# A four-layer graph network on one core: who adds h and x in the second dense part, and what the last edge layer loads

## The chip, the cores and the metric

One core of one Trainium2 chip runs the whole program. The metric is the device time of one execution in microseconds (us). Before the change it is 2669.36 us, the median of 3 runs that lie between 2667.3 and 2671.09.

## The reference

There are 50000 nodes of 128 features and 12500 edges, sorted by their destination. Four layers follow each other, each of the form x = x + layer(relu(norm(x))):

- layer 0: attention over 4 heads and a sum over the edges, then 0.5·z + 0.7·silu(z);
- layer 1: a sum of edge features per destination, and a perceptron with two matrices;
- layer 2: a mean over a node's in-edges, one matrix (128 to 128), leaky relu;
- layer 3: attention with 4 heads to 256 features, leaky relu, then attention with one head back to 128, leaky relu. What comes out is x3 + h3 + leaky(...), where x3 is the residual stream and h3 = relu(norm(x3)).

So the last step needs the sum x3 + h3, both for the nodes without in-edges and for those with them. All is in fp32.

## The kernel before

Nodes without in-edges need no edges at all, so the kernel has a dense path for all 50000 nodes and an edge path for the 12500 rows that belong to edges (100 tiles of 125 edges; row 0 of a tile of 126 carries the running sum of a destination that began in the tile before). A unit of the edge path is 4 tiles, so there are 25 units. A group of the dense path is 512 nodes, so there are 98 groups. The tables t2, t3, t4 in memory hold the node rows first and then the edge rows.

Three blocks run one after the other:

1. `dense_first` beside the edge flows p0, q0, l01;
2. `dense_second` (tiles named db_) beside `layer2` (l2), `project_third` (p3), an attention softmax q3, and `layer3_first` (l3). The edge flows stand one behind another;
3. `gather_last` (g4), a softmax q4 and `layer3_second` (l4), with no dense part beside them.

In a block each engine runs one list of instructions, in order. The list is merged from the flows: `PLAN` gives each flow a start, a period and a place for each stage, `paced` (line 312) yields a stage of unit u at start + u·period + place, and the engine's flows are merged by that number. The plan fixes only the order on an engine; the waits on semaphores fix the time. All numbers of a flow's plan are changed at once when it is planned anew.

What the change touches:

- `dense_second`, line 669: GpSimd takes the power -0.5 of the variances (`rstd`, line 721, 128x4) and adds `db_xh` = `db_h` + `db_x` (`xh`, line 726, 128x512). ScalarE makes h in `norm`. VectorE takes statistics (412), `var` (793), `shift` (72), two leaky relus (84; `c1` of 128x1024 and `l4` of 128x512) and the last sum `final` (815), which reads `db_xh`. TensorE transposes h (`tr`, 766), multiplies (`mm3`, 773) and multiplies back (`mm4`, 95 and 99). The load of the next x waits until `xh` of four groups ago has read its buffer.
- `layer2`, line 1796: GpSimd gathers rows by four indirect DMAs per unit (1856). VectorE makes x3 (1949), the statistics with a Newton root in 13 small steps (412, 1365 to 1370), and the sum `l_xh` = x3 + h3 (1965), which SyncE stores in `dst_rows` (`keep_xh`).
- `layer3_second`, line 2320: SyncE loads per unit the rows `l_go` of t4 and `l_xh` of `dst_rows`, in three buffers each. VectorE makes `l_ma` (2413) and `l_mb` (2420), TensorE sums them in `l_pz`, ScalarE copies `l_y`, VectorE applies leaky relu (84) and adds `l_out` = `l_xh` + `l_l` (2433). GpSimd scatters `l_out` by four indirect DMAs (2352). `l_out` has two buffers, so a sum waits until the scatters of two units ago have landed.
- `gather_last`, line 2290: VectorE clears row 0 of the load tiles (2300) and GpSimd gathers 100 tiles (2308).

Of the kernel before, what the change touches and what calls it, by code (L numbers as in the profile page):

```python
# [30 lines left out]
D = 128  # L31
# [76 lines left out]
def load_weights(nc, ctx, a):  # L108
# [30 lines left out]
    with ExitStack() as tmp:  # L139
# [161 lines left out]
}  # L301
# [367 lines left out]
def dense_second(nc, w, e, t3_dram, t4_dram, out_dram):  # L669
# [46 lines left out]
    @fl.on("gpsimd")  # L716
    def _(pool):
        def rstd(u):
            pool.wait_ge(var_ready, u + 1)
            past(pool, h_ready, u + 1 - NQ)  # L720
            pool.tensor_tensor(at(RS, u)[:, :], at(VE, u)[:, :], w.half[:, 0:TG], ALU.pow).then_inc(rstd_ready, 1)  # L721

        def xh(u):
            pool.wait_ge(h_ready, u + 1)
            past(pool, out_ready, u + 1 - len(XH))
            pool.tensor_tensor(at(XH, u)[:, :, :], at(H, u)[:, :, :], at(X, u)[:, :, :], ALU.add).then_inc(xh_ready, 1)  # L726

        yield from paced(groups, plan, [(rstd, "rstd"), (xh, "xh")])

# [54 lines left out]
    def _(dve):  # L784
# [1011 lines left out]
def layer2(nc, w, e, t2, t3):  # L1796
# [67 lines left out]
    def _(act):  # L1864
# [63 lines left out]
    def _(dve):  # L1928
# [390 lines left out]

def layer3_second(nc, w, e, t4, src4, sm, out_dram, loads, zeroed, ready):  # L2320

    fl = Flow(nc, "l4")
    plan = PLAN["l4"]
    units, N = e.units, e.nodes
    GO, XH = loads
    MA, MB, Y, L, OUT = (fl.sb(n, [Q, TG, D], 2) for n in ("ma", "mb", "y", "l", "out"))
    PZ = fl.ps("pz", [Q, 2, TG, D], 2)
    own_loaded, xh_loaded, scattered = fl.sems("own_loaded", 3), fl.sems("xh_loaded", 3), fl.sems("scattered", 2)
    ma_ready, mb_ready, z_done, c_ready, y_ready, l_ready, out_ready = (fl.sem(n) for n in (
        "ma_ready", "mb_ready", "z_done", "c_ready", "y_ready", "l_ready", "out_ready"))  # L2330
# [79 lines left out]
    def _(dve):  # L2410
# [6 lines left out]
        def mb(u):  # L2417
# [19 lines left out]
        yield from paced(units, plan, [(mb, "mb"), (ma, "ma"), (leaky, "leaky"), (final, "final")])  # L2437

# [3 lines left out]
def sparse_and_dense(nc, ctx, w, e, a, tables, out_dram):  # L2442
# [17 lines left out]
    with ExitStack() as held:  # L2460
# [52 lines left out]
```

## Time and profile before

| what | value |
|---|---|
| median of 3 runs | 2669.36 us |
| the profiled execution, its time | 2675.3 us |
| its span | 2673.6 us |
| PE, DVE, ACT, POOL busy | 80%, 71%, 59%, 64% of the span |
| block 2 | from about 1190 to 2310 us |
| block 3 | from about 2310 us to the end |

PE is TensorE's matmuls, PEld its weight loads, DVE is VectorE, ACT ScalarE, POOL GpSimd, SP SyncE. An instruction's start is counted from the start of the span. "Busy" of a pipelined matmul ends where a model puts it. An engine's idle time is put down to what ended it.

### The profile page before, as it was taken

The numbers are of one execution on the slowest core, as the hardware profiler recorded it, in microseconds if no ns is written. First come the engines' busy times: TensorE is split into PE (matmuls) and PEld (weight loads), VectorE is DVE, ScalarE is ACT, GpSimd is POOL, SyncE is SP. The second block draws the span as 40 slices with busy tenths as digits, with TensorE's granted clock in tenths as the row PEclk, the third lists the DMA queues.
The fourth block names the chain that finished last, engine by engine and source line by source line (L and its number), as shares of the span: only waits on it lengthen the run. The fifth ranks groups of instructions, "written<-read, shape, count | busy, mean of one in ns | idle before, by whom it ended". The sixth has DMA issues, their size and how long they took to land. (4 is left out here: it accounts for less than half of the span.)

```text
span 2673.6 us, 42425 instructions
## 1 busy us (share of the span) xinstructions
PE 2146.0 (80%) x12041; PEld 1501.2 (56%) x12041; DVE 1907.8 (71%) x5068; ACT 1564.1 (59%) x3752; POOL 1714.2 (64%) x1387
## 2 busy tenths in 40 slices
PE   3599999997799899968889799986799999400575
PEld 2466666665566566645666477764466666200453
DVE  5699999989888787947999776669766665300532
ACT  0588888876668687746767677764455554100121
POOL 0888888858888888437776788823332220377387
PEclk9799999997899999988989999998799999755555
DMA  1344455443555454445666466642334443211142
GB/s 26 91 149 151 154 152 162 152 105 63 115 129 157 126 149 138 148 122 151 211 211 206 157 189 181 180 144 82 109 121 129 140 131 123 69 42 40 51 120 80
DMA packets 232923, 344.37 MB, mean 129 GB/s; under 512 B 68279, under 2 KB 86224, under 8 KB 232691
## 3 DMA queue, kind: packets, MB, share of 16 engines
q1 hardware_dynamic: 178291, 303.36, 36.8%
q0 software_dynamic: 54400, 38.30, 7.1%
q8 instruction: 99, 1.62, 0.3%
q14 instruction: 133, 1.09, 0.1%
HBM read 161.91 MB, written 179.95 MB: 128 GB/s over the span
## 5 line engine op out<-in xcount | busy, mean ns | idle before, releaser
L721 POOL TENSOR_TENSOR db_rs<-db_ve,half 128x4 f32<-128x4 f32 x98 | 150.2, 1533 | 370.2 <-DVE db_ve L793 369.2
L78 ACT ACTIVATE da_h<-da_x,da_nm,da_rs 128x128 f32<-128x128 f32 x784 | 322.3, 490 | 71.5 <-DVE da_nm L72 71.1
L482 POOL TENSOR_TENSOR da_rs<-da_ve,half 128x4 f32<-128x4 f32 x294 | 313.6, 1078 | 66.1 <-DVE da_ve L615 63.2
L99 PE MATMUL db_pa<-w,db_c1t 128*128 128x130 f32 x1568 | 242.2, 300 | 0.0
L412 DVE BATCH_NORM_STATS2 da_st<-da_x 128x6 f32<-128x256 f32 x588 | 222.8, 420 | 7.8 <-DMA da_x<-in_x_dram 5.5
L563 PE MATMUL da_p<-ident,da_h 128*128 128x128 f32 x1176 | 172.6, 286 | 67.1 <-DVE da_x L650 40.8
L773 PE MATMUL db_pa<-db_ht,w 128*128 128x512 f32 x392 | 203.8, 645 | 18.3 <-ACT db_ht L741 18.3
L99 PEld LDWEIGHTS db_pa<-w,db_c1t 128*128 128x128 f32 x1568 | 203.1, 201 | 25.6 <-issue 3.8
L2308 POOL DMA_INDIRECT src<-t,e_at x100 | 121.2, 1212 | 135.6 <-POOLq L401 99.6
L516 ACT ACTIVATE da_ht<-da_p 128x512 f32<-128x512 f32 x294 | 168.6, 595 | 42.7 <-PE da_p L563 40.6
L563 PEld LDWEIGHTS da_p<-ident,da_h 128*128 128x128 f32 x1176 | 142.0, 148 | 86.8 <-DVE da_h L66 39.5
L84 DVE SCALAR_TENSOR_TENSOR db_c1t<-db_c1z 128x1024 f32<-128x1024 f32 x98 | 130.9, 1336 | 73.5 <-ACT db_c1z L748 73.4
L2352 POOL DMA_INDIRECT out_dram<-l_out,e_row x100 | 126.6, 1266 | 73.4 <-issue 73.1
L78 ACT ACTIVATE db_h<-db_x,db_nm,db_rs 128x128 f32<-128x128 f32 x392 | 161.0, 490 | 15.5 <-DVE db_nm L72 15.5
L2026 POOL DMA_INDIRECT p_xs<-t,e_at x100 | 143.3, 1433 | 27.8 <-issue 27.8
L494 POOL DMA_INDIRECT e_at<-pos,e_src x100 | 133.1, 1331 | 38.0 <-issue 36.8
L726 POOL TENSOR_TENSOR db_xh<-db_h,db_x 128x512 f32<-128x512 f32 x98 | 141.2, 1441 | 17.3 <-ACT db_h L78 16.5
L1856 POOL DMA_INDIRECT l_hs<-t,e_at x100 | 134.0, 1340 | 26.0 <-issue 25.1
L487 POOL DMA_INDIRECT pos<-e_place,e_row x100 | 126.5, 1265 | 35.9 <-issue 35.2
L1429 POOL DMA_INDIRECT p_xs<-in_x_dram,e_src x100 | 132.1, 1321 | 26.3 <-issue 26.1
L1429 POOL DMA_INDIRECT p_xd<-in_x_dram,e_dst x100 | 123.7, 1237 | 28.2 <-issue 26.8
L1133 PE MATMUL q_pin<-ident,logits 126*100 126x126 f32 x26 | 4.1, 290 | 168.2 <-DMA src<-t,e_at 166.1
(334 smaller groups left out, 5978.8 us busy)
## 6 DMA issues: line engine op xcount, KB each, us to landing
t<-db_g SPq DMA_DIRECT2D x97, 260.0 KB
da_x<-in_x_dram SPq DMA_DIRECT2D x98, 256.0 KB, 3.2
db_x<-t SPq DMA_DIRECT2D x98, 256.0 KB
t<-da_h SPq DMA_DIRECT2D x97, 256.0 KB, 3.5
t<-da_x SPq DMA_DIRECT2D x97, 256.0 KB
out_dram<-db_out SPq DMA_DIRECT2D x97, 256.0 KB
l_x<-dst_rows SPq DMA_DIRECT2D x50, 224.0 KB
third<-p_vs SPq DMA_DIRECT2D x25, 448.0 KB
```

The costliest lines, as they stand in the source:

```text
L78: last = act.activation(out[:, j, :], x[:, j, :], ACT.Relu, bias=nm[:, j:j + 1], scale=rs[:, j:j + 1])
L99: last = pe.matmul(pa[:, j, 0:D + 2], ct[:, c, j, :], w.w4[:, c, :], start=False, stop=j % 2 == 1 and c == w.C3 - 1)
L412: last = dve.bn_stats(st[:, h, :], x[:, 2 * h:2 * h + 2, :].rearrange("p b n -> p n b"))
L482: pool.tensor_tensor(at(RS, u)[:, :], at(VE, u)[:, :], w.half[:, 0:TG], ALU.pow).then_inc(rstd_ready[k], 1)
L516: act.activation(at(HT[k], u)[:, :, :], PS[k][:, :, :], ACT.Relu if k == 1 else ACT.Copy)\
L563: last = pe.transpose(PS[k][:, j, :], at(H[k], u)[:, j, :], w.ident[:, :])
L721: pool.tensor_tensor(at(RS, u)[:, :], at(VE, u)[:, :], w.half[:, 0:TG], ALU.pow).then_inc(rstd_ready, 1)
L726: pool.tensor_tensor(at(XH, u)[:, :, :], at(H, u)[:, :, :], at(X, u)[:, :, :], ALU.add).then_inc(xh_ready, 1)
L773: last = pe.matmul(pa[:, c, :], w.w3[:, c * P:(c + 1) * P], at(HT, u)[:, :, :].rearrange("p t n -> p (t n)"), start=True, stop=True)
L1429: pool.indirect_dma_start(out=at(tiles, u)[1:Q, j, :], out_offset=None, in_=x_dram, in_offset=bass.IndirectOffsetOnAxis(ap=rows[:, t:t + 1 ...
L1856: pool.indirect_dma_start(out=at(HS, u)[1:Q, j, :], out_offset=None, in_=t2, in_offset=bass.IndirectOffsetOnAxis(ap=e.at[:, t:t + 1], axis ...
L2026: pool.indirect_dma_start(out=at(XS, u)[1:Q, j, :], out_offset=None, in_=t3, in_offset=bass.IndirectOffsetOnAxis(ap=e.at[:, t:t + 1], axis ...
```

## The change

The sum of h and x in `dense_second` is made by VectorE in place of GpSimd. `layer2` no longer makes and stores x3 + h3; the last edge layer loads the rows of x3 (from t3) and of h3 and adds them itself, on VectorE. The plans of all flows of block 2 and of l4 are new, which changes the order of stages on every engine. Core of the diff:

```diff
 # PLAN (start, period, places), all of block 2 and l4
-    "dense_second": (40.8, 8.72, {
-        "load": 1.11, "stats": 0.00, "var": 2.35, "rstd": 14.28, "shift": 9.61, "norm": 10.52, "xh": 32.79,
-        "tr": 17.39, "turn": 17.73, "mm3": 20.78, "c1z": 21.36, "c1": 28.98, "mm4": 31.50, "g": 31.99, "l4": 47.43,
-        "final": 50.95, "keep4": 69.40, "keep": 74.92,}),
+    "dense_second": (24.9, 9.53, {
+        "load": 0.00, "stats": 1.29, "var": 4.00, "rstd": 19.27, "shift": 9.24, "norm": 9.96, "xh": 25.05,
+        "tr": 17.26, "turn": 17.00, "mm3": 20.64, "c1z": 22.78, "c1": 28.94, "mm4": 33.24, "g": 33.14, "l4": 41.35,
+        "final": 56.00, "keep4": 46.00, "keep": 73.02,}),
-    "l2": (25.6, 8.73, {
...
+    "l2": (2.7, 9.52, {
...
-    "p3": (307.0, 8.74, {
...
+    "p3": (310.2, 9.52, {
...
-    "q3": (556.79, 0.8, 2.0),
-    "l3": (685.5, 11.98, {
...
+    "q3": (585.16, 0.8, 2.0),
+    "l3": (714.1, 11.10, {
...
-    "l4": (282.8, 10.36, {
...
+    "l4": (333.9, 8.78, {
...
+        "xh": 14.74, "leaky": 17.81, "final": 18.14, "sc0": 10.33, "sc1": 11.86, "sc2": 13.59, "sc3": 17.41,}),
 # dense_second: gpsimd
-        def xh(u):
-            pool.wait_ge(h_ready, u + 1)
-            past(pool, out_ready, u + 1 - len(XH))
-            pool.tensor_tensor(at(XH, u)[:, :, :], at(H, u)[:, :, :], at(X, u)[:, :, :], ALU.add).then_inc(xh_ready, 1)
-
-        yield from paced(groups, plan, [(rstd, "rstd"), (xh, "xh")])
+        yield from paced(groups, plan, [(rstd, "rstd")])
 # dense_second: vector
+        def xh(u):
+            dve.wait_ge(h_ready, u + 1)
+            past(dve, out_ready, u + 1 - len(XH))
+            dve.tensor_tensor(at(XH, u)[:, :, :], at(H, u)[:, :, :], at(X, u)[:, :, :], ALU.add).then_inc(xh_ready, 1)
 # layer2: sync, scalar, vector
-        def keep_xh(u):
-            sp.wait_ge(xh_ready, u + 1)
-            move(sp, own_rows(e.x, 0, e, u), at(XH, u)[1:Q], at(xh_stored, u))
-            past(act, xh_ready, u + 1 - 2)
-            past(dve, xh_ready, u + 1 - 2)
+            past(dve, h3_ready, u + 1 - 2)
-        def xh(u):
-            dve.wait_ge(h3_ready, u + 1)
-            past(dve, at(xh_stored, u), 32 * (u // 2))
-            dve.tensor_tensor(at(XH, u)[:, :, :], at(X3, u)[:, :, :], at(H3, u)[:, :, :], ALU.add).then_inc(xh_ready, 1)
 # layer3_second: sync, vector
-            move(sp, at(XH, u)[1:Q], own_rows(e.x, 0, e, u), at(xh_loaded, u))
+            move(sp, at(X3, u)[1:Q], own_rows(t3, N, e, u), at(rows_loaded, u))
+            move(sp, at(H3, u)[1:Q], own_rows(e.h3, 0, e, u), at(rows_loaded, u))
+        def xh(u):
+            dve.wait_ge(at(rows_loaded, u), 4 * turns(rows_loaded, u))
+            dve.tensor_tensor(at(X3, u)[:, :, :], at(X3, u)[:, :, :], at(H3, u)[:, :, :], ALU.add).then_inc(xh_ready, 1)
-            dve.wait_ge(at(xh_loaded, u), 2 * turns(xh_loaded, u))
-            dve.tensor_tensor(at(OUT, u)[:, :, :], at(XH, u)[:, :, :], at(L, u)[:, :, :], ALU.add).then_inc(out_ready, 1)
+            dve.wait_ge(xh_ready, u + 1)
+            dve.tensor_tensor(at(OUT, u)[:, :, :], at(X3, u)[:, :, :], at(L, u)[:, :, :], ALU.add).then_inc(out_ready, 1)
```

## Rows read from the trace of the kernel before

**Rows 1.** The page, busy time, share of the span and instructions of each engine.

```profile
PE 2146.0 (80%) x12041; PEld 1501.2 (56%) x12041; DVE 1907.8 (71%) x5068; ACT 1564.1 (59%) x3752; POOL 1714.2 (64%) x1387
```

**Rows 2.** Stretches: length, PE, PEld, DVE, ACT, POOL busy, clock, DMA share, GB/s.

```profile
1250.00:1300.00 50.00, 47.14 (x289) 32.01 (x288) 48.10 (x132) 38.68 (x104) 39.97 (x29) 1.00 0.66 195
1300.00:1350.00 50.00, 43.23 (x249) 29.68 (x250) 48.48 (x123) 35.15 (x92) 40.08 (x29) 0.94 0.68 207
...
1600.00:1650.00 50.00, 48.34 (x293) 37.22 (x293) 33.71 (x111) 36.41 (x82) 42.07 (x32) 0.97 0.63 185
...
1800.00:1850.00 50.00, 31.99 (x150) 20.55 (x149) 48.93 (x88) 21.26 (x42) 16.50 (x11) 0.89 0.26 83
...
2000.00:2050.00 50.00, 49.99 (x285) 33.43 (x284) 33.95 (x43) 27.04 (x66) 15.11 (x10) 1.00 0.39 126
```

**Rows 3.** Timeline of DVE beside l2: start, us, engine, line, operation.

```profile
1247.30 0.68 DVE L1965 TENSOR_TENSOR l_xh<-l_x,l_h 126x512 f32<-126x512 f32 x1
...
1257.48 2.65 DVE L1965 TENSOR_TENSOR l_xh<-l_x,l_h 126x512 f32<-126x512 f32 x1
...
1345.54 2.65 DVE L1965 TENSOR_TENSOR l_xh<-l_x,l_h 126x512 f32<-126x512 f32 x1
1348.11 0.68 DVE L84 SCALAR_TENSOR_TENSOR l_l<-l_z 126x512 f32<-126x512 f32 x1
1348.71 0.68 DVE L815 TENSOR_TENSOR db_out<-db_xh,db_l 128x512 f32<-128x512 f32 x1
...
1356.55 2.66 DVE L1965 TENSOR_TENSOR l_xh<-l_x,l_h 126x512 f32<-126x512 f32 x1
...
1474.35 1.04 DVE L1965 TENSOR_TENSOR l_xh<-l_x,l_h 126x512 f32<-126x512 f32 x1
```

**Rows 4.** Timeline of POOL beside l2, idle time before in brackets.

```profile
1345.04 1.28 POOL L1856 DMA_INDIRECT l_hs<-t,e_at  x1 [0.23 <-issue]
1346.35 1.28 POOL L726 TENSOR_TENSOR db_xh<-db_h,db_x 128x512 f32<-128x512 f32 x1
1347.81 1.47 POOL L1856 DMA_INDIRECT l_hs<-t,e_at  x1 [0.18 <-issue]
1349.59 1.49 POOL L1856 DMA_INDIRECT l_hs<-t,e_at  x1 [0.30 <-issue]
1351.38 1.21 POOL L1856 DMA_INDIRECT l_hs<-t,e_at  x1 [0.30 <-issue]
1353.84 1.99 POOL L721 TENSOR_TENSOR db_rs<-db_ve,half 128x4 f32<-128x4 f32 x1 [1.25 <-DVE db_ve L793]
```

**Rows 5.** Timeline of PE between l2 and p3, dense groups alone.

```profile
1492.24 0.63 PE L766 MATMUL db_pa<-ident,db_h 128*128 128x128 f32 x4 [0.78 <-ACT db_g L756]
1493.56 1.98 PE L773 MATMUL db_pa<-db_ht,w 128*128 128x512 f32 x4 [0.69 <-ACT db_ht L741]
...
1498.93 0.63 PE L766 MATMUL db_pa<-ident,db_h 128*128 128x128 f32 x4 [0.79 <-ACT db_g L756]
```

**Rows 6.** Timeline of DVE beside the softmax q3.

```profile
1798.88 2.25 DVE L1194 TENSOR_TENSOR q_far<-q_own,e_penr 100x984 f32<-100x984 f32 x1
...
1802.98 1.17 DVE L1194 TENSOR_TENSOR q_far<-q_own,e_penr 100x968 f32<-100x968 f32 x1
...
1847.08 1.61 DVE L1194 TENSOR_TENSOR q_far<-q_b,e_penr 100x372 f32<-100x372 f32 x1
```

**Rows 7.** Groups by line in block 3: busy, mean ns, idle before and its releaser.

```profile
L2352 POOL DMA_INDIRECT out_dram<-l_out,e_row x100 | 126.6, 1266 | 73.4 <-issue 73.1 <-DVE l_out L2433 0.3
...
L2433 DVE TENSOR_TENSOR l_out<-l_xh,l_l 126x512 f32<-126x512 f32 x25 | 17.4, 696 | 78.9 <-DMA out_dram<-l_out,e_row 78.9
```

**Rows 8.** Timeline of block 3, POOL and DVE in one unit of l4.

```profile
2582.86 1.19 POOL L2352 DMA_INDIRECT out_dram<-l_out,e_row  x1 [0.30 <-issue]
...
2584.24 0.68 DVE L2420 TENSOR_TENSOR l_mb<-l_go,sm_own 126x512 f32<-126x512 f32 x1
2584.36 1.62 POOL L2352 DMA_INDIRECT out_dram<-l_out,e_row  x1 [0.32 <-issue]
```

More of the change, by code:

```diff
@@ L817, in _ @@
         yield from paced(groups, plan, [
-            (stats, "stats"), (var, "var"), (shift, "shift"), (c1, "c1"), (l4, "l4"), (final, "final")])
+            (stats, "stats"), (var, "var"), (shift, "shift"), (c1, "c1"), (xh, "xh"), (l4, "l4"), (final, "final")])
     return fl
@@ L1802, in layer2 @@
     HO, X2 = fl.sb("ho", [Q, TG, D], 3), fl.sb("x2", [Q, TG, D], 3)
-    HM, Z2, L2, X3, H3, XH = (fl.sb(n, [Q, TG, D], 2) for n in ("hm", "z2", "l2", "x3", "h3", "xh"))
+    HM, Z2, L2, X3, H3 = (fl.sb(n, [Q, TG, D], 2) for n in ("hm", "z2", "l2", "x3", "h3"))
     AT = fl.sb("at", [P, TG, Q], 2)
@@ L1809, in layer2 @@
     PC = fl.ps("pc", [1, 4 * D], 1)[0]
-    got, own_loaded, x2_loaded, x3_stored, h3_stored, xh_stored = (fl.sems(n, k) for n, k in (
-        ("got", 5), ("own_loaded", 3), ("x2_loaded", 3), ("x3_stored", 2), ("h3_stored", 2), ("xh_stored", 2)))
+    got, own_loaded, x2_loaded, x3_stored, h3_stored = (fl.sems(n, k) for n, k in (
+        ("got", 5), ("own_loaded", 3), ("x2_loaded", 3), ("x3_stored", 2), ("h3_stored", 2)))
     (dve_step, zeroed, hm_ready, agg_done, c_done, c_ready, at_ready, mm_done, z2_ready, l2_ready, x3_ready, rs_ready,
-     nm_ready, h3_ready, xh_ready) = (fl.sem(n) for n in (
+     nm_ready, h3_ready) = (fl.sem(n) for n in (
          "dve_step", "zeroed", "hm_ready", "agg_done", "c_done", "c_ready", "at_ready", "mm_done", "z2_ready",
-         "l2_ready", "x3_ready", "rs_ready", "nm_ready", "h3_ready", "xh_ready"))
+         "l2_ready", "x3_ready", "rs_ready", "nm_ready", "h3_ready"))
     @fl.on("sync")
@@ L1833, in keep_h @@
             move(sp, own_rows(e.h3, 0, e, u), at(H3, u)[1:Q], at(h3_stored, u))
-        def keep_xh(u):
-            sp.wait_ge(xh_ready, u + 1)
-            move(sp, own_rows(e.x, 0, e, u), at(XH, u)[1:Q], at(xh_stored, u))
         yield plan[0]
         sp.wait_ge(zeroed, 1)
-        yield from paced(units, plan, [(load_h, "load_h"), (load_x, "load_x"), (keep_x, "keep_x"), (keep_h, "keep_h"),
-                                       (keep_xh, "keep_xh")])
+        yield from paced(units, plan, [(load_h, "load_h"), (load_x, "load_x"), (keep_x, "keep_x"), (keep_h, "keep_h")])
     @fl.on("gpsimd")
@@ L1960, in nm @@
             layer_shift(dve, at(NM, u), moments(at(ST, u))[:, :, 1], at(RS, u)).then_inc(nm_ready, 1)
-        def xh(u):
-            dve.wait_ge(h3_ready, u + 1)
-            past(dve, at(xh_stored, u), 32 * (u // 2))
-            dve.tensor_tensor(at(XH, u)[:, :, :], at(X3, u)[:, :, :], at(H3, u)[:, :, :], ALU.add).then_inc(xh_ready, 1)
-        yield from paced(units, plan, [(z2, "z2"), (l2, "l2"), (x3, "x3"), (bn, "bn"), (nm, "nm"), (xh, "xh")])
+        yield from paced(units, plan, [(z2, "z2"), (l2, "l2"), (x3, "x3"), (bn, "bn"), (nm, "nm")])
     def over(eng):
@@ L1972, in over @@
             eng.wait_ge(h3_stored[s], 32 * len(range(s, units, 2)))
-            eng.wait_ge(xh_stored[s], 32 * len(range(s, units, 2)))
     fl.over = over
@@ L2317, in gather_last, with layer3_second @@
     return fl.given_back()
-def layer3_second(nc, w, e, t4, src4, sm, out_dram, loads, zeroed, ready):
+def layer3_second(nc, w, e, t3, t4, src4, sm, out_dram, loads, zeroed, ready):
     fl = Flow(nc, "l4")
@@ L2324, in layer3_second @@
     units, N = e.units, e.nodes
-    GO, XH = loads
+    GO, X3, H3 = loads
     MA, MB, Y, L, OUT = (fl.sb(n, [Q, TG, D], 2) for n in ("ma", "mb", "y", "l", "out"))
     PZ = fl.ps("pz", [Q, 2, TG, D], 2)
-    own_loaded, xh_loaded, scattered = fl.sems("own_loaded", 3), fl.sems("xh_loaded", 3), fl.sems("scattered", 2)
-    ma_ready, mb_ready, z_done, c_ready, y_ready, l_ready, out_ready = (fl.sem(n) for n in (
-        "ma_ready", "mb_ready", "z_done", "c_ready", "y_ready", "l_ready", "out_ready"))
+    own_loaded, rows_loaded, scattered = fl.sems("own_loaded", 3), fl.sems("rows_loaded", 3), fl.sems("scattered", 2)
+    ma_ready, mb_ready, z_done, c_ready, y_ready, l_ready, xh_ready, out_ready = (fl.sem(n) for n in (
+        "ma_ready", "mb_ready", "z_done", "c_ready", "y_ready", "l_ready", "xh_ready", "out_ready"))
     @fl.on("sync")
@@ L2430, in final @@
             dve.wait_ge(l_ready, u + 1)
-            dve.wait_ge(at(xh_loaded, u), 2 * turns(xh_loaded, u))
+            dve.wait_ge(xh_ready, u + 1)
             past(dve, at(scattered, u), 16 * TG * (u // 2))
-            dve.tensor_tensor(at(OUT, u)[:, :, :], at(XH, u)[:, :, :], at(L, u)[:, :, :], ALU.add).then_inc(out_ready, 1)
+            dve.tensor_tensor(at(OUT, u)[:, :, :], at(X3, u)[:, :, :], at(L, u)[:, :, :], ALU.add).then_inc(out_ready, 1)
         yield plan[0]
         ready(dve)
-        yield from paced(units, plan, [(mb, "mb"), (ma, "ma"), (leaky, "leaky"), (final, "final")])
+        yield from paced(units, plan, [(mb, "mb"), (ma, "ma"), (xh, "xh"), (leaky, "leaky"), (final, "final")])
     return fl.given_back()
@@ L2471, in sparse_and_dense @@
         loads = tuple([held.enter_context(nc.sbuf_tensor(f"l4_{n}{s}", [Q, TG, width], F32)) for s in range(3)]
-                      for n, width in (("go", D + 2), ("xh", D)))
-        g4 = gather_last(nc, w, e, t4, src4, loads[0] + loads[1])
+                      for n, width in (("go", D + 2), ("x3", D), ("h3", D)))
+        g4 = gather_last(nc, w, e, t4, src4, loads[0] + loads[1] + loads[2])
         q4 = edge_softmax(nc, w, e, "q4", 1, src4[:, :, D:D + 1], logits[:, :, 0:1], logits[:, :, 1:2], 0.0, sm, True, g4.over)
-        l4 = layer3_second(nc, w, e, t4, src4, sm, out_dram, loads, g4.zeroed, q4.over)
+        l4 = layer3_second(nc, w, e, t3, t4, src4, sm, out_dram, loads, g4.zeroed, q4.over)
         run(nc, [g4, q4, l4])
```

8 lines of the change are left out of this document (4 added, 4 removed), and 17 rows, old and new, of the table PLAN.

## The prediction, made before the changed kernel was run

> **What bounds the kernel now.** The page's shares [rows 1] name no bound: TensorE is busy 80%, VectorE 71%. I therefore read block 2 by stretches [rows 2], because the changed sum runs beside four different edge flows. Beside l2 (1300 to 1350 us) VectorE is busy 48.5 of 50 us, TensorE 43.2 at a granted clock of 0.94. Beside p3 TensorE is busy 48.3 of 50. Beside q3 VectorE 48.9 of 50. Beside l3 TensorE 49.99 of 50. So VectorE is the bound beside l2 and q3, TensorE beside p3 and l3, and one edit will have four answers.
>
> Next I read the timeline of VectorE beside l2 [rows 3]. The sum l_xh takes 0.68 us at 1247.30 but 2.65 us at 1345.54, and the step of the loop, from one l_xh to the next, is 1356.55 - 1345.54 = 11.01 us. GpSimd's timeline [rows 4] has the reason: db_xh, 1.28 us long, lies at 1346.35, inside that l_xh, and a gather ends just ahead of it. The two engines exclude each other there: VectorE is held 1.97 us for 1.28 us of GpSimd's work (2.65 - 0.68). From the l_xh at 1257.48 to the one at 1474.35 there are 20 steps in 216.9 us, 10.84 each; in most of them l_xh is long.
>
> **The change beside l2.** VectorE now: 11.01 us a step. Removed: l_xh, from 1345.54 to the next instruction at 1348.11, 2.57 us. Added: db_xh on VectorE, 128x512 with two SBUF inputs, like db_out, 0.68 us long; back to back such sums begin 0.60 us apart (1348.11 to 1348.71). Sum: 11.01 - 2.57 + 0.60 = 9.04 us. That one sum leaves and one comes is even; the gain is the hold of 1.97 us.
>
> What is late next? TensorE. A step holds 26 matmuls of a dense group (4 + 4 + 18) and 32 of a unit of l2 (24 + 8), 58 in all. At a granted clock of 1.00, 289 matmuls were busy 47.14 us (1250 to 1300, rows 2), so 58 take 9.46 us. That is above 9.04, so TensorE takes over, and not all of the 1.97 comes back. Beside p3, where TensorE already bounds, it is busy 97%, which would make 9.46 / 0.967 = 9.8; busy time is modelled and somewhat long, so I take 9.6, between 9.46 and 9.8. GpSimd's own list is 1.51 + 1.65 + 1.79 + 1.51 + 2.2 = 8.7 us without db_xh (four gathers, the power, with their gaps, rows 4), below it. Twenty steps at 9.6 are 192 us: 25 us less. Bounds: at 9.04, 181 us, 36 less; at 10.1, 202 us, 15 less. SyncE loses the store of l_xh, 250 KB a unit, which nobody waits for.
>
> The rule in the Trainium skill, "SBUF — State Buffer", section "Who interferes with whom", is that a VectorE instruction with two SBUF inputs and a GpSimd instruction that reads SBUF shut each other out for a whole instruction. The trace agrees that it happens, but not on the size: by the rule one db_xh would hold VectorE at most its own 1.28 us, the row shows 1.97. By 1.28 the VectorE step would be 9.73 instead of 9.04, and the gain of 20 steps some 22 us.
>
> **Beside p3.** TensorE is at 97% [rows 2]. VectorE is busy 34 of 50 us, so 0.60 us a group is hidden; without that cover it costs 30 x 0.60 = 18 us. The order on TensorE is new, its work is not. I take -1 us, from -6 (its idle 3% of 285 us, with two thirds regained) to +4.
>
> **Beside q3.** VectorE bounds, and here its own work grows: db_xh is added and nothing of l2 goes. By the plans' starts q3 runs beside (685.5 - 556.8) / 8.72 = 14.8 groups before and (714.1 - 585.2) / 9.53 = 13.5 after. Added 13.5 x 0.60 = 8 us; one group and a third less, 1.3 x 3.2 = 4 us less (3.2 is VectorE's dense work of a group as an estimate: `c1`, of double size, 1.2, `l4` and `final` 0.60 each, 0.8 for the statistics and the small ones); the holds that go: q_far took 2.25 us against 1.17 for nearly the same size; five instructions up to 1850 us are longer by about 1.0, the first and last of them shown [rows 6], and I take eight over the whole of q3, 8 us. Together -4, from -12 to +4.
>
> **Beside l3.** TensorE is full, VectorE busy 34 of 50: 0.60 us a group is hidden. But more groups are left for this stretch: q3 has 1.3 fewer, and the start of l3 lies at group (714.1 - 24.9) / 9.53 = 72.3 against (685.5 - 40.8) / 8.72 = 73.9. 1.6 groups more at TensorE's cost of one, 6.69 us from one transpose to the next less its waits of 0.79 and 0.69 [rows 5], so 5.2, are +8 us. The same 1.6 groups less, where 1.3 are counted, give 0.3 x 6.7 = 2 us back in the lead-ins: -2.
>
> **Block 3.** GpSimd bounds: its 100 scatters take 1266 ns in the mean with 0.30 us between them, and VectorE waits 78.9 us for their landing ahead of l_out [rows 7]. The new sum has 0.6 us of VectorE ahead of l_mb in every unit; that idle time is its cover (78.9 / 25 = 3.2 us a unit), else 25 x 0.60 = 15 us. The order stays the same otherwise: final, ma, the sum, mb, leaky. Queued behind the sum's wait for its rows are mb and leaky; the rows were loaded about two units earlier. The price is elsewhere: a scatter that begins in a VectorE sum takes 1.62 instead of 1.19 us [rows 8], and VectorE's run of four becomes a run of five. None more: 0. One more each unit: 25 x 0.43 = 11. I take the middle, +5. SyncE has two more loads a unit, but its list has nothing else. Three more row clears on VectorE lie beside the 100 gathers, in which VectorE has nothing else to do: nothing.
>
> The skill's same page and section infers that descriptor generation of GpSimd's DMAs is not held up by such sums, as it needs the write interface. Here 1.62 against 1.19 us speaks against it. By that rule the term of block 3 would be 0 instead of +5.
>
> **Sum.** -25 - 1 - 4 + 8 - 2 + 5 = -19 us on an execution of 2675.3 us (span 2673.6): 2656. The median of the three runs is 6 us below that execution, and the difference is applied to it: 2669.4 - 19 = 2650.
>
> **The rivals.**
>
> (a) VectorE, not TensorE, stays the bound beside l2. For it: the busy time of pipelined matmuls is modelled, and the granted clock is 0.94 now, so a denser TensorE would run faster. Against: the stretch at clock 1.00 gives 9.46. Then 9.04 a step, -36, and block 3 at 0: -36 - 1 - 4 + 6 = -35, 2634 us.
>
> (b) The collisions do not go but change partner. The new sum also reads two SBUF inputs, and gathers and the power stay on GpSimd; of the 2.65 us of l_xh, 0.81 passed before db_xh began, while the gather of 1345.04 ran, which is 0.1 more than the whole sum needs alone. For it too: scatters and VectorE sums do stretch each other [rows 8]. Against: l_l and db_out are 0.68 us although gathers run beside them [rows 3, 4]. If each of four gathers costs 0.3 us (the largest stretch of a gather, 1.49 against 1.21, rows 4), a step is 10.2, 13 us are gained, block 3 costs 11: -13 - 1 - 4 + 6 + 11 = -1, 2668 us: no change.
>
> (c) The other side: TensorE waits beside l3. In the new order VectorE has `xh` and `final` ahead of `c1`, and `mm4` waits for `c1`; before, `c1` came ahead of `final`. TensorE is full there, so each wait counts in full. If both (0.60 + 0.60) show in each of 26 groups, +31 us: 2650 + 31 = 2681, slower. It decides from 19 / 26 = 0.73 us a group. Against: VectorE has 16 of 50 us free, and groups are two deep in buffers.
>
> (d) That the sum is still made on GpSimd or stored cannot be: both stages are gone from the lists.
>
> **How the numbers follow.** Forecast 0.57, (a) 0.20, (b) 0.13, (c) 0.10. The likeliest is 2650, its own range 2636 to 2662 (-33 to -7: the bounds -36 and -15 beside l2 with part of the others). For 8 in 10 the range reaches into (a) and (b): 2626 to 2669. What can be told from no change is 0.2%, 5.3 us: faster is below 2664. That is nearly all of the forecast (0.56), all of (a) and a little of (b) (0.02): 0.78. Within: 0.01 + 0.10 of (b) + 0.01 of (c), 0.12. Slower: 0.01 + 0.09, 0.10.
>
> **What would show it.** Beside l2 no VectorE sum above 0.75 us in the steady stretch, a step of 9.6 us, VectorE idle waiting for TensorE's l_px, TensorE at 94% or more with a clock near 1.00. (a) would show a step of 9.0 with VectorE full. (b) would show sums of 1 us and more beside gathers. Beside q3 about the same length; beside l3 TensorE at 99% and a stretch longer by some 8 us; (c) would show TensorE idle ahead of mm4 with c1 as releaser. In block 3 scatters of 1266 to 1370 ns in the mean. The prediction is wrong if the step beside l2 stays above 10.3, or if TensorE beside l3 is below 97% busy.

## The result and the profile after

The kernel after takes 2630.31 us in the median of four executions (2623.82 to 2636.45), the kernel before 2669.07 beside it (2667.3 to 2671.09). The ratio is 0.9851, with a 95% interval of 0.9834 to 0.9868: 39 us less, where I had predicted 19 less. The profiled execution of after took 2629.5 us with a span of 2627.8; that of before had a span of 2673.6, so the two traces differ by 45.8 us, 7 more than the medians, because the profiled execution of before lies 6 us above its median.

The stretches beside l2, of the kernel after. Columns: stretch, its length, busy time and instructions of TensorE, its weight loads, VectorE, ScalarE and GpSimd, granted clock, DMA share, GB/s.

```profile
1250.00:1300.00 50.00, 50.00 (x306) 33.70 (x305) 46.18 (x147) 40.80 (x113) 39.17 (x27) 1.00 0.70 214
1300.00:1350.00 50.00, 50.00 (x309) 34.07 (x308) 45.70 (x145) 39.14 (x108) 40.82 (x27) 1.00 0.72 219
1350.00:1400.00 50.00, 50.00 (x310) 34.10 (x309) 45.93 (x150) 40.59 (x112) 40.47 (x28) 1.00 0.72 219
```

TensorE has no idle time left, where it was busy 47.1 and 43.2 of 50 us in [rows 2]. VectorE's timeline there shows why it could fill up (columns: start, duration, engine, line, operation, output and inputs, shapes, and in brackets the idle time before it with its releaser):

```profile
1335.53 0.68 DVE L804 TENSOR_TENSOR db_xh<-db_h,db_x 128x512 f32<-128x512 f32 x1
1336.13 0.69 DVE L84 SCALAR_TENSOR_TENSOR l_l<-l_z 126x512 f32<-126x512 f32 x1
1336.73 0.69 DVE L815 TENSOR_TENSOR db_out<-db_xh,db_l 128x512 f32<-128x512 f32 x1
1337.33 0.69 DVE L1943 TENSOR_TENSOR l_x<-l_x,l_l 126x512 f32<-126x512 f32 x1
...
1340.40 0.69 DVE L84 SCALAR_TENSOR_TENSOR db_l<-db_g 128x512 f32<-128x512 f32 x1 [0.35 <-ACT db_g L751]
...
1345.11 0.68 DVE L804 TENSOR_TENSOR db_xh<-db_h,db_x 128x512 f32<-128x512 f32 x1
```

No sum is long any more (2.65 us in [rows 3]); the new db_xh takes 0.68 us. The step, from db_xh to db_xh, is 1345.11 - 1335.53 = 9.58 us here and 9.51 in most steps, and VectorE waits 0.35 us for db_g, behind TensorE. What remains of the meeting of the two engines is on GpSimd, in the same microseconds:

```profile
1334.60 1.21 POOL L1851 DMA_INDIRECT l_hs<-t,e_at  x1 [0.30 <-issue]
1336.12 2.99 POOL L1851 DMA_INDIRECT l_hs<-t,e_at  x1 [0.30 <-issue]
...
1341.26 1.04 POOL L721 TENSOR_TENSOR db_rs<-db_ve,half 128x4 f32<-128x4 f32 x1 [0.63 <-DVE db_ve L788]
...
1345.62 3.09 POOL L1851 DMA_INDIRECT l_hs<-t,e_at  x1 [0.31 <-issue]
```

One gather a step takes 3 us instead of 1.21. It lies beside VectorE's row of instructions with two 512-wide inputs, of which db_xh is one. GpSimd still waits for db_ve afterwards, so this costs nothing. From the page (line, operation, count, busy us and mean ns, idle time before it):

```profile
PE 2131.8 (81%) x12041; PEld 1495.2 (57%) x12041; DVE 1878.1 (71%) x5169; ACT 1560.3 (59%) x3752; POOL 1568.2 (60%) x1289
...
L721 POOL TENSOR_TENSOR db_rs<-db_ve,half 128x4 f32<-128x4 f32 x98 | 129.7, 1324 | 510.7 <-DVE db_ve L788 510.4
...
L2341 POOL DMA_INDIRECT out_dram<-l_out,e_row x100 | 130.0, 1300 | 73.5 <-issue 71.6
L1851 POOL DMA_INDIRECT l_hs<-t,e_at x100 | 156.1, 1561 | 28.6 <-issue 28.6
```

The shares say as little as in [rows 1]. What says much is a ledger by landmarks: the start of the first and the last instruction of each edge flow in both traces, and beside it how many groups of the second dense part lie between two landmarks, counted by the starts of db_c1t (with a fraction for the one under way).

| from, to | before us | after us | difference | predicted | groups before, after |
|---|---|---|---|---|---|
| start of the program to first l_pc of l2 | 1209.0 | 1204.6 | -4.4 | 0 | |
| first to last l_pc of l2 | 254.3 | 230.3 | -24.0 | -25 | 21.1, 22.2 |
| last l_pc to first `third` store of p3 | 74.6 | 55.7 | -18.9 | -2 | 9.4, 7.5 |
| first to last `third` store (p3) | 237.7 | 238.4 | +0.7 | -1 | 24.1, 24.2 |
| last of these to first l_pv (q3) | 171.9 | 163.1 | -8.8 | -4 | 18.3, 17.3 |
| first to last l_pv (l3) | 351.5 | 356.8 | +5.3 | +8 | 24.1, 25.9 |
| last l_pv to first l_ma (g4, q4) | 202.8 | 203.5 | +0.7 | 0 | |
| first l_ma to the end (block 3) | 171.8 | 175.4 | +3.6 | +5 | |

Of the first row, 2.3 us lie ahead of block 2, where nothing was changed, and between e8, e9 and e12 below, which do not differ there, this row varies from 1202.0 to 1206.8 us. Most of the surplus lies in one row: the way from l2 to p3, 17 of the 27 us by which the traces differ more than predicted; q3 has 5, the first row 4 and l3 3. Two things had to be found out: what made that way short, and whether beside l2 it is really the engine of db_xh that made the gain. Both edits of the code and the lists of due times were changed together, so the first experiments take them apart.

### The profile page after: what moved, and what is told of

It is laid out like the page before. It is cut to its first block and busy times, and to the rows that moved or that the text cites. A ratio compares the mean times of both kernels' runs of the same rounds, so it can differ in the third digit from the quotient of the medians.

```text
span 2627.8 us, 42406 instructions
## 1 busy us (share of the span) xinstructions
PE 2131.8 (81%) x12041; PEld 1495.2 (57%) x12041; DVE 1878.1 (71%) x5169; ACT 1560.3 (59%) x3752; POOL 1568.2 (60%) x1289
## 5 line engine op out<-in xcount | busy, mean ns | idle before, releaser
L721 POOL TENSOR_TENSOR db_rs<-db_ve,half 128x4 f32<-128x4 f32 x98 | 129.7, 1324 | 510.7 <-DVE db_ve L788 510.4
L99 PE MATMUL db_pa<-w,db_c1t 128*128 128x130 f32 x1568 | 235.6, 294 | 0.0
L99 PEld LDWEIGHTS db_pa<-w,db_c1t 128*128 128x128 f32 x1568 | 197.2, 196 | 24.6 <-issue 1.6
L1851 POOL DMA_INDIRECT l_hs<-t,e_at x100 | 156.1, 1561 | 28.6 <-issue 28.6
L1429 POOL DMA_INDIRECT p_xs<-in_x_dram,e_src x100 | 132.7, 1327 | 26.4 <-issue 25.9
L2014 POOL DMA_INDIRECT p_xs<-t,e_at x100 | 129.3, 1293 | 28.0 <-issue 28.0
L84 DVE SCALAR_TENSOR_TENSOR db_c1t<-db_c1z 128x1024 f32<-128x1024 f32 x98 | 120.1, 1225 | 32.4 <-ACT db_c1z L743 31.0
L751 ACT ACTIVATE db_g<-db_pa 128x520 f32<-128x520 f32 x98 | 59.2, 604 | 134.1 <-PE db_pa L99 134.1
```

Of the source, the lines that this page charges most:

```text
L99: last = pe.matmul(pa[:, j, 0:D + 2], ct[:, c, j, :], w.w4[:, c, :], start=False, stop=j % 2 == 1 and c == w.C3 - 1)
L1429: pool.indirect_dma_start(out=at(tiles, u)[1:Q, j, :], out_offset=None, in_=x_dram, in_offset=bass.IndirectOffsetOnAxis(ap=rows[:, t:t + 1 ...
L1851: pool.indirect_dma_start(out=at(HS, u)[1:Q, j, :], out_offset=None, in_=t2, in_offset=bass.IndirectOffsetOnAxis(ap=e.at[:, t:t + 1], axis ...
```

## The experiments

Theory 1: the hold of VectorE by GpSimd's db_xh is what beside l2 cost, and the way to p3 is as long as the lists place dense groups in it. Rivals: beside l2 the gain is only one sum less; the way to p3 was long because p3 waits for the stored sum. The first four expectations put this way, or "drain", at near 40 us before and 32 after. Neither is the ledger's row, which has 74.6 and 55.7 us; read them as "as before" and "as after".

**e1_old_lists.** Both edits of the code, with the lists of the kernel before.

```diff
 PLAN = {  # everything as in the kernel before, and
     "l4": (282.8, 10.36, {
+        "xh": 10.76,
```

> Both edits of the code, with the starts and due times (so the order on every engine) of the kernel before; only the new sum of block 3 gets a due time there. Theory 1, the shorter drain between l2 and p3 comes from the new order: the step beside l2 is 9.5 to 9.7 us, the way from the last l_pc to the first store of p3 stays near 40 us, and the time is 2669 - 24 (l2) + 4 (block 3) - 4 (q3) = 2645 us. Theory 2, it comes from the stored sum that p3 no longer waits for: that way is 32 to 33 us here too, and the time is about 2630 to 2637 us.

Measured: 2686.96 us (ratio 1.006, 1.0041 to 1.008): slower than before. Neither theory had this. The step beside l2 is not 9.6 but 11.5 us (db_xh at 1309.60 and at 1321.13), 11.0 in the mean of its steps. VectorE's waits there (1260 to 1440 us; total, times, longest), and then one step of VectorE's and of SyncE's timeline:

```profile
DVE db_st L413 <- DMA db_x<-t: 32.5, 16, 3.4
```

```profile
1309.60 0.67 DVE L805 TENSOR_TENSOR db_xh<-db_h,db_x 128x512 f32<-128x512 f32 x1
...
1310.31 0.32 SPq L701 DMA_DIRECT2D db_x<-t  x1
...
1314.10 0.76 DVE L413 BATCH_NORM_STATS2 db_st<-db_x 128x6 f32<-128x256 f32 x2 [2.01 <-DMA db_x<-t]
```

VectorE waits 2 us in each step for a load that its own db_xh has let go. The load of group u+4 needs the buffer of group u, which is free when xh(u) has read it (four buffers, `past(sp, xh_ready, u + 1 - NS)`). In the old list xh is due at 32.79 and the statistics of group u+4 at 4 x 8.72 + 0.00 = 34.88, 2.1 us later; from the end of db_xh to the start of db_st pass 3.8 us. On GpSimd the same due time did no harm, because GpSimd's list ran ahead of VectorE's: in the kernel before, 13.3 us pass from the end of db_xh to these statistics. Moved to VectorE, the stage stands in one row with the instruction that waits for its load. The new list has it at 25.05 and the statistics at 4 x 9.53 + 1.29 = 39.4: 14 us for the flight. The gain beside l2 is gone by this wait (255.6 us from first to last l_pc, 254.3 before); what makes e1 slower than before is the way to p3 (80.6 us), q3 (177.3) and block 3. So the due time of xh is a part of this change that I had passed over.

**e2_move_undone.** The kernel after, with `xh` back on GpSimd at the same due time.

```diff
-        yield from paced(groups, plan, [(rstd, "rstd")])
+        yield from paced(groups, plan, [(rstd, "rstd"), (xh, "xh")])   # on gpsimd, and gone from vector
```

> The kernel after with db_xh back on GpSimd, everything else as after. Theory 1, the gain beside l2 is the hold of VectorE by db_xh: VectorE's step is 9.04 - 0.60 + 1.97 = 10.4 us, a db_xh of GpSimd makes a VectorE sum long, and with 24 steps the time is 2630 + 24 x 0.9 = 2652 us; the drain stays at 32 us. Rival, the gain is that one sum of VectorE is gone (l_xh), and the hold finds idle time now: step 9.5 as in after, time 2628 to 2634 us.

Measured: 2783.06 us (ratio 1.042, 1.0402 to 1.0439). Neither: every stretch from l2 to q3 is longer, l2 by 29 us (259.4), the way to p3 by 25 (81.1), p3 by 85 (323.0 instead of 238.4 from its first to its last store), q3 by 13. The page of this kernel has the reason:

```profile
L727 POOL TENSOR_TENSOR db_xh<-db_h,db_x 128x512 f32<-128x512 f32 x98 | 134.4, 1372 | 584.4 <-DVE db_out L816 565.3
```

At 25.05 GpSimd, whose list runs ahead, comes to db_xh before VectorE's `final` of four groups earlier has freed the buffer; it waits 565 us in all for db_out, with the gathers behind it. In l2's steady steps no VectorE sum is long in this kernel. The db_xh meets l_x there, and it is db_xh that takes 1.57 us instead of 1.28 (GpSimd's timeline, then VectorE's):

```profile
1301.57 1.57 POOL L727 TENSOR_TENSOR db_xh<-db_h,db_x 128x512 f32<-128x512 f32 x1 [1.50 <-DVE db_out L816]
```

```profile
1301.34 0.69 DVE L1944 TENSOR_TENSOR l_x<-l_x,l_l 126x512 f32<-126x512 f32 x1
```

So e1 and e2 say the same from both sides: the place in the list belongs to the engine. As tests of what the hold costs both are spoilt, and e5 to e7 repeat them, and e3, with a due time that fits.

**e3_move_only** and **e4_drop_only.** The kernel before with one edit each: db_xh on VectorE, or l_xh and its store gone.

```diff
 # e3: dense_second
-        yield from paced(groups, plan, [(rstd, "rstd"), (xh, "xh")])
+        yield from paced(groups, plan, [(rstd, "rstd")])               # xh in vector's list
 # e4: layer2; layer3_second adds the two loaded rows itself, as in the kernel after
-                                       (keep_xh, "keep_xh")])
-        yield from paced(units, plan, [(z2, "z2"), (l2, "l2"), (x3, "x3"), (bn, "bn"), (nm, "nm"), (xh, "xh")])
+        yield from paced(units, plan, [(z2, "z2"), (l2, "l2"), (x3, "x3"), (bn, "bn"), (nm, "nm")])
```

> The kernel before with db_xh moved from GpSimd to VectorE; the sum l_xh, its store and the order stay. Theory 1, the hold is the gain: VectorE's step is 11.01 - 1.97 + 0.60 = 9.64 us, 20 steps give 27 us, the drain stays near 40 us: 2669 - 25 - 4 = 2640 to 2645 us. Rival, a VectorE with one sum more gains nothing: the step stays near 11, 2669 us or more.

Measured: 2689.3 us (1.0064, 1.0043 to 1.0086), as e1: VectorE waits 22.9 us in 16 steps for db_x. Theory 1's 2640 to 2645 was wrong for the same reason. Yet nothing but the engine differs here from the kernel before, and the hold is gone (1260 to 1440 us; 2506 ns in the mean before); the wait for the load has taken its place:

```profile
L1966 DVE TENSOR_TENSOR l_xh<-l_x,l_h 126x512 f32<-126x512 f32 x16 | 10.8, 678 | 0.0
```

> The kernel before without l_xh and its store (the last edge layer adds its two rows), db_xh stays on GpSimd, order as before. Theory 1: db_xh of GpSimd meets the next sum of VectorE instead, step 11.01 - 0.60 = 10.4 us, 12 us less beside l2, drain near 40 us, block 3 +4: 2659 us. Theory 2, the store was what p3 waited for: 8 us less on top, 2651 us. Rival, the collision goes with l_xh: step 9.5, 2645 us.

Measured: 2657.32 us (0.9945, 0.9926 to 0.9964); theory 1 had 2659. From first to last l_pc 240.6 us, 13.7 less than before (12 expected). The way to p3 is 68.3 us with 9.3 groups, 6 less than before, so p3 did not wait for the store to the extent of the 19 us. In the kernel before, GpSimd comes to p3's first instruction without any wait for a store, straight from the dense part's db_xh:

```profile
1492.73 1.60 POOL L726 TENSOR_TENSOR db_xh<-db_h,db_x 128x512 f32<-128x512 f32 x1
1494.28 1.93 POOL L2018 MEMSET p_xs<- 1x512 f32 x4
```

VectorE's groups by line, 1260 to 1440 us, of e4 (count, busy us, mean ns):

```profile
L84 DVE SCALAR_TENSOR_TENSOR l_l<-l_z 126x512 f32<-126x512 f32 x17 | 43.2, 2540 | 0.6
...
L816 DVE TENSOR_TENSOR db_out<-db_xh,db_l 128x512 f32<-128x512 f32 x17 | 11.5, 679 | 0.0
```

l_xh is gone, and now l_l, 0.68 us long in [rows 3], takes 2.54. It reads l_z twice (`in0=z`, `in1=z`), and it is held as the sum of two tensors was: the hold has passed to the next 512-wide instruction beside GpSimd's db_xh.

**e5_old_lists_xh_earlier.** e1 with one number changed.

```diff
-        ... "norm": 10.52, "xh": 32.79,
+        ... "norm": 10.52, "xh": 24.07,
```

> As e1 (both edits of the code, lists of the kernel before), with one due time changed: the new VectorE stage xh of the second dense part is due at 24.07 instead of 32.79, one group earlier. Theory: in e1 VectorE waits about 2 us a step for db_x, because the load of group u+4 is let go by the xh of group u, and in VectorE's list that xh stands just one load's flight ahead of the statistics of group u+4. One group earlier leaves 8.7 us more for the flight: no such wait, a step of 9.5 to 9.7 beside l2, and 2669 - 24 (l2) - 4 (q3) + 4 (block 3) = 2645 us; the way from the last l_pc to the first store of p3 stays at 70 to 80 us with 10 or 11 groups in it, if the number of dense groups there is what makes it long. Rival: the order of the whole lists is what e1 lacks, the stage's place alone gives little: 2675 us or more.

Measured: 2640.22 us (0.9878, 0.9862 to 0.9895), 47 us less than e1 by one due time, and 10 more than the kernel after (7 by the ratios to the kernel before). The wait for db_x is gone, TensorE is full (the stretch beside l2 of e5):

```profile
1300.00:1350.00 50.00, 50.00 (x313) 34.22 (x312) 45.91 (x148) 41.13 (x113) 39.48 (x27) 1.00 0.75 224
```

From first to last l_pc 224.2 us, less even than after; the way to p3 is 65.2 us with 9.1 groups. The new lists as a whole are not needed for the gain beside l2; they bring the rest.

**e6_move_only_xh_earlier.** e3 with the same number changed.

> As e3 (only db_xh moved to VectorE, l_xh and its store kept, old lists), with the stage xh due one group earlier, at 24.07. If the hold of VectorE by GpSimd's db_xh is the whole gain and e3 lost it to the late load, VectorE's step is 11.01 - 1.97 + 0.60 = 9.6 us, from first to last l_pc 230 to 235 us, and the time 2641 to 2648 us. Rival: with l_xh kept VectorE has 0.6 us a step more than in e5 and is the bound again; then from first to last l_pc 12 us more than in e5.

Measured: 2644.62 us (0.9898, 0.9878 to 0.9918; two executions). From first to last l_pc 227.4 us: 27 less than before, although l_xh and its store are still there, and only 3 more than e5, not 12. VectorE is at 48.1 of 50, TensorE at 49.5:

```profile
1300.00:1350.00 50.00, 49.49 (x306) 33.79 (x306) 48.10 (x152) 40.49 (x109) 43.79 (x27) 1.00 0.83 247
```

The move alone brings the whole gain beside l2; dropping the stored sum brings almost nothing on top, since TensorE is by then the bound.

**e7_move_undone_xh_later.** e2 with `"xh": 25.05` made 34.58.

> As e2 (the kernel after with db_xh back on GpSimd), with the stage due one group later, at 34.58, so that GpSimd doesn't stand waiting for the out buffer's `final` (there db_xh waited 565 us for db_out in all, 85 us of it showing beside p3). Theory: what is left is the price of the engine alone, as in the kernel with the sum dropped only: from first to last l_pc 240 us instead of 230, p3 at 238 again, time 2640 to 2652 us. Rival, GpSimd's list is not the trouble in e2 and the stretch beside p3 stays over 300 us: 2750 us or more.

Measured: 2648.98 us (0.9916, 0.9894 to 0.9938), p3 at 235.0 us. By theory 1: 19 us above the kernel after (17 by the ratios) for the engine and the due time that goes with it. From first to last l_pc 237.3 us instead of 230.3; the way to p3 is 64.3 us, with 8.2 groups. The hold has moved to a third partner (groups by line, 1260 to 1440 us, of e7):

```profile
L84 DVE SCALAR_TENSOR_TENSOR db_l<-db_g 128x512 f32<-128x512 f32 x18 | 39.1, 2170 | 0.0
...
L84 DVE SCALAR_TENSOR_TENSOR l_l<-l_z 126x512 f32<-126x512 f32 x18 | 12.4, 692 | 0.0
```

**e8_later_starts** and **e11_all_start_earlier.** The kernel after with p3, q3 and l3 two groups (19.06 us) later, or earlier. e8:

```diff
-    "p3": (310.2, 9.52, {   "q3": (585.16, 0.8, 2.0),   "l3": (714.1, 11.10, {
+    "p3": (329.26, 9.52, {  "q3": (604.22, 0.8, 2.0),   "l3": (733.16, 11.10, {
```

> The kernel after with the starts of p3, q3 and l3 19.06 us later (two groups of the second dense part), nothing else. Theory 1, the way from the last l_pc to the first store of p3 is as long as the dense groups that the lists place in it: two more groups, 2 x 6.7 = 13 us longer (56 to 69 us, 9 groups), and two less beside l3, 2 x 5.2 = 10 us less there, time 2633 us. Theory 2, it is the drain of l2 and its stores, the groups find room: the way stays at 56 us, the time falls by up to 10 us to 2620.

> The kernel after with the starts of p3, q3 and l3 19.06 us earlier: two dense groups fewer between the last l_pc and the first store of p3, two more beside l3. If that way goes on following its number of groups at 7.2 us each, it is 56 - 14 = 41 us with 5.5 groups, l3 10 us longer, time 2626 us. Rival: with so few groups the drain of l2 itself (its last stores, then gathers, then a unit of p3) sets the length, at about 50 us, and the time is 2634 us or more.

Measured: e8 2633.71 us (0.9857, 0.9825 to 0.9889), e11 2640.58 (0.9887, 0.9845 to 0.9928), two executions each, 2626.96 and 2640.47, 2631.44 and 2649.72: the times cannot tell them apart, the traces can. e8 has 9.6 groups between the last l_pc and the first store of p3, and the way is 69.1 us, 13.4 longer than in after, as theory 1 has it; that it fits to the microsecond is luck, as the unchanged kernel gives 55.7 and 58.7 us (e12), so a group costs 5 to 6.4 us here. e11 has 5.6 groups, and the way is 56.5 us, not 41: the rival. Its floor shows in the waits of GpSimd (1433 to 1490 us of e11), against the same instruction's place in the kernel after and in e8:

```profile
POOL p_xs L2007 <- DMA dst_rows<-l_h: 17.3, 1, 17.3
```

```profile
1454.69 1.91 POOL L2006 MEMSET p_xs<- 1x512 f32 x4 [0.63 <-DMA dst_rows<-l_h]
```

```profile
1468.77 1.91 POOL L2007 MEMSET p_xs<- 1x512 f32 x4
```

p3 begins with this clearing. In e11 it stands 17.3 us in wait for the last store of l2, in after 0.63 us, in e8 not at all: there the list brings it late. The kernel after sits at the knee, at 56 to 59 us: as few groups as the drain allows. Fewer are only moved to l3 (366.7 us instead of 356.8).

**e9_l3_starts_earlier** and **e10_l3_starts_later.** The kernel after with the start of l3 alone at 704.57, or at 733.16.

> The kernel after with the start of l3 alone 9.53 us earlier: one group of the second dense part moves from the stretch of q3 to that of l3. Beside l3 a group costs 5.2 us. Theory 1, in q3 it costs what the stretch shows in the mean, 163.1 us by 17.3 groups, 9.4 us: then 4 us less, 2626 us. Theory 2, it costs only VectorE's own work of a group, 3.2 + 0.6 = 3.8 us as in my prediction: then 1 us more, 2632 us. Read from the trace: the stretch of q3 154 or 159 us, that of l3 362.

> The kernel after with the start of l3 alone 19.06 us later: two groups more beside q3, two fewer beside l3. Theory 1 (9.4 us a group in q3): the stretch from the last store of p3 to the first l_pv 182 us, that of l3 346, time 2639 us. Theory 2 (3.8 us): 171 and 346 us, time 2628 us.

Measured: e9 2629.08 us (0.9853, 0.9834 to 0.9871), e10 2634.89 (0.9865, 0.9846 to 0.9885; two executions). The stretch of q3 is 161.6 us with 16.2 groups (e9), 163 with 17.3 (after), 174.8 with 19.3 (e10): 1.3 us a group from e9 to after, 6.2 from after to e10, with a granted clock of 0.76 in the middle of q3 in all three. Neither 9.4 nor 3.8 is the price; what makes the two differ, no run shows. Beside l3 it is as it was worked out: 361.5, 356.8, 347.2 us with 26.9, 25.9, 23.9 groups, 4.7 and 4.8 a group.

**e12_after_again.** The kernel after, unchanged.

> The kernel after once more, unchanged, beside the others: 2624 to 2636 us, the stretches within 3 us of those of its first trace, but for q3, where the two traces of e8 and of after differ by 7.5 us at an equal number of groups and other granted clocks (0.76 to 0.92 against 0.88 to 0.93): if the clock made that difference, this trace shows 155 to 163 us in line with its clock there.

Measured: 2630.4 us (0.9845, 0.9829 to 0.9862). All stretches within 3.4 us of the first trace, the way to p3 58.7 us with 7.7 groups. q3 is at 162.9 us. The stretches of q3 in e12, both traces having 17.4 groups there:

```profile
1729.00:1779.00 50.00, 33.91 (x160) 21.00 (x159) 37.48 (x67) 24.29 (x49) 7.87 (x6) 0.91 0.28 95
1779.00:1829.00 50.00, 37.99 (x152) 23.47 (x150) 45.28 (x101) 20.33 (x41) 5.72 (x5) 0.76 0.24 80
1829.00:1892.00 63.00, 47.62 (x219) 30.59 (x220) 48.12 (x94) 33.57 (x65) 13.01 (x13) 0.89 0.38 118
```

and in e11:

```profile
1728.50:1778.00 49.50, 33.32 (x171) 21.67 (x169) 37.28 (x66) 23.29 (x46) 7.49 (x5) 0.93 0.29 96
1778.00:1828.00 50.00, 36.48 (x166) 22.14 (x166) 47.92 (x110) 26.12 (x51) 6.35 (x6) 0.90 0.29 96
1828.00:1884.00 56.00, 43.17 (x198) 27.81 (x198) 46.41 (x88) 28.36 (x57) 13.65 (x13) 0.88 0.42 128
```

The number to read is the granted clock in the middle row, a mean over the two levels of 1.2 and 2.4 GHz. Where it is 0.76, 152 matmuls are busy 37.99 us; at 0.90, 166 take 36.48. After and e12 are on the first side with 163 us, e8 and e11 on the second with 155.6 us each. Between these four the 7.5 us go with the clock; that it causes them isn't shown, and e7, with db_xh on GpSimd, has 0.90 in the middle and still takes 162.6 us. What decides which of the two a kernel gets, no run here shows.

## Why the prediction was right or wrong

**Beside l2: right.** Predicted -25 by a step of 9.6 with TensorE as the next bound; measured -24.0, step 9.58, TensorE 50.00 of 50 at a clock of 1.00. That the hold was the cause is shown in two halves. With only the engine changed (e3) it is gone, and with the due time fitted as well (e6 against before) the stretch is 27 us shorter; changed back (e7 against after) it is 7 us longer and the hold is there again. Not tried was the kernel before with the new due time on GpSimd; e2 shows that such a place can spare VectorE the hold, but at the price of GpSimd's wait. The rival that only one sum less counts has 14 us (e4), but these do not come on top of the 27: with db_xh moved, TensorE bounds. Rival (a) fell: VectorE is free for 4 us in 50, and the step did not reach 9.04. Rival (b) fell as a time: collisions did change partner, from db_xh and l_xh to a gather of 3 us beside four sums, but it is the gather that stretches, and GpSimd has room. In e4 and e7, with db_xh on GpSimd, the hold did change partner, to l_l and db_l.

**The failed step: the lead-ins, "-2".** I took the groups missing before l3 (1.6), took away those missing in q3 (1.3), and priced the remainder of 0.3. Missing before l3 are 72.93 - 71.15 = 1.8, in q3 1.0, both near. But the stretch of l2 holds 1.1 more, in part since the dense part starts earlier against l2 (its first db_c1t 22.0 us behind the first l_pc, 26.5 before), and these came without an excess over the forecast beside l2; no run varied them alone. So the way from l2 to p3 has 1.9 fewer, not 0.3. The lists say it: from `a3` of the last unit of l2, which makes the last l_pc, to `store` of the first unit of p3 are 344.03 - 251.26 = 92.8 us, 10.6 groups of 8.72, before, and 344.63 - 260.73 = 83.9, 8.8 groups of 9.53, after: 1.8 fewer. I had compared two starts where a count between each pair of landmarks was wanted. At the slope of e8 against after, 13.4 us for 2.1 groups, 1.9 groups are 12 us (10 by e8 against e12). The other 7 of the 19, a term that the prediction did not have at all: with about 9.3 groups the way is 74.6 us before, 68.3 in e4, 68.8 in e6 and 65.2 in e5, so either edit of the code takes about 6 us of it and both some 7, once the 0.3 groups are allowed for; what in the drain they speed up was not tied to an instruction.

**Beside p3: right** (+0.7 against -1): the new sum is hidden.

**Beside q3: the sign and the range right, the size not.** -8.8 against -4. One group went, not 1.3, and its price of 3.2 us of VectorE's work was no good measure: e9 and e10 show 1.3 to 6.2. The two terms of the engine, +8 for the added sums and -8 for the holds that go, do cancel: e6 has the old lists with db_xh on VectorE, and its q3 is as long as before (171.9 us), with VectorE no busier although 18 sums of 0.69 us came in. Before, and then e6 (q3 as one stretch):

```profile
1775.00:1947.00 172.00, 126.35 (x557) 79.99 (x556) 136.16 (x253) 81.98 (x162) 61.00 (x42) 0.85 0.34 107
```

```profile
1742.00:1914.00 172.00, 129.38 (x559) 81.59 (x559) 135.10 (x270) 81.39 (x161) 34.59 (x24) 0.83 0.34 107
```

So the term that was mis-sized is the third, -4 for the fewer groups: with both edits at the old lists q3 takes 170.1 us (e5), and 7 of the 8.8 us come with the new lists. How much of that is the group, how much the order and how much goes with the clock (7.5 us between kernels with equally many groups), stays open.

**Beside l3: right in kind.** +5.3 against +8. The groups were 1.8 more, not 1.6; each costs 4.7 to 4.8 us (e9, e10) where I had 5.2, which makes 8.6. The 3 us between that and 5.3 are the new lists' own: with 23.9 groups they take 347.2 us (e8, e10), the old ones 351.5 with 24.1 (before, e1, e4, e5). My 1.6 and 5.2 met the 8.6 by two small errors, and the gain of the new order within l3 was not in the sum. Rival (c) fell: no wait of TensorE for c1 shows beside l3, and TensorE is full there (kernel after):

```profile
2000.00:2050.00 50.00, 50.00 (x283) 33.63 (x281) 28.34 (x43) 28.38 (x70) 5.37 (x4) 1.00 0.43 136
```

**Block 3: right.** +3.6 against +5. The scatters' mean is 1295 to 1310 ns in every kernel with the sum in block 3 and 1261 to 1278 in those without (before, e3, e6). The page of e6:

```profile
L2353 POOL DMA_INDIRECT out_dram<-l_out,e_row x100 | 126.1, 1261 | 73.5 <-issue 73.2
```

100 scatters at 1300 instead of 1266 ns are 3.4 us. The stretch is 175.5 us in e5 and 171.3 in e6, which differ in the dropped sum. I had taken the middle of 0 and 11; it is the lower third.

**What the prediction didn't see at all: the due time.** It priced the move by the engines' time and called the order "new" without asking what it protects. With the old due time the change costs 16 us instead of bringing 39 (e1). Had the lists been left alone, the forecast would have been wrong in sign. The rivals lacked this one: a load let go by the moved instruction, and waited for by its new engine.

The rule of the Trainium skill, "SBUF — State Buffer", section "Who interferes with whom", that a VectorE instruction with two SBUF inputs and a GpSimd instruction reading SBUF shut each other out for a whole instruction, is borne out by e4 and e7, where a two-input VectorE instruction beside db_xh is the long one, and by e2, where it is db_xh that grows, by 0.3 us. The size stays above the rule's in e4: 2540 - 678 = 1.86 us for a db_xh of 1.28. There l_l starts 0.7 us ahead of db_xh in the records and ends 0.56 us behind it, as do db_l in e7 and l_xh in [rows 3, 4] (1348.19 against 1347.63): the held instruction seems to do its work after db_xh, however early it is recorded to start. Why it is held before db_xh is recorded to start, no run shows. The inference in the same section of the Trainium skill that descriptor generation escapes such sums is not borne out: the gather at 1336.12 us took 2.99 instead of 1.21 us beside them.

## What to carry to other kernels

When a stage moves to another engine, look up what its end sets free (here a buffer for a load) and who on the new engine waits for that: its due time has to move with it, or a four-deep buffer turns into a wait of 2 us a step. When lists are replanned, count the units of background work between each pair of landmarks, not from the starts of the plan; each unit costs a different time by where it falls (5 to 6.4 us on the way to p3 until the drain's floor of 56 to 59 us, 4.8 beside l3). And a change that wins by ending an engine's hold has to be tested with the rest of the lists fitted to it: e2 and e7 differ by 134 us in one due time.

## What the runs showed of the hardware

- A sum of two 128x512 tensors on GpSimd held one VectorE instruction of that size for 1.5 to 1.9 us in the mean beyond its own 0.68, longer than the sum's 1.28 itself, and that is also one that reads a single tensor twice (l_l, db_l), not only a sum of two. In e2, where GpSimd had waited for db_out and l_x had started 0.23 us ahead, l_x stayed at 0.69 us and the sum on GpSimd took 1.57.
- The other way round, one gather a step took 3.0 us instead of 1.21 beside four 512-wide VectorE instructions in a row, and the scatters of block 3 took 34 ns more in the mean with one VectorE sum a unit more.
- In the middle of q3 TensorE's granted clock was 0.76 in two traces and 0.90 in two others of nearly the same order and as many groups, with 7.5 us between them.
- Moving starts by one or two groups around the kernel after gave 2629 to 2641 us, none faster than it by more than the spread of its own executions.
